# First attention: fp16 pairs for queries and keys, integer probabilities split by a view

## The diff under test

Queries, keys, their low parts and the subtracted maxima are held as fp16 instead of fp32r. The exponential gets a bias of log(2^25) and is written as a 32-bit integer. Its upper 16 bits, seen as an fp16 number, are the high part; one GpSimd operation scales its lower 16 bits (seen as uint16) by 2^-24 into an fp16 low part, in all steps. The values are scaled by 2^5, and a second copy of each head's values, scaled by 2^-16, goes with the low part; VectorE makes it once for a head. The bias of the values gets tensors of its own.

```diff
-        q_stack, k_stack = two("q_stack", N, F32R), two("k_stack", N, F32R)
-        q_row, k_low = two("q_row", N, F32R), two("k_low", N, F32R)
-        v_head = two("v_head", NT * VW, F16)
+        q_stack, k_stack = two("q_stack", N, F16), two("k_stack", N, F16)
+        q_row, k_low = two("q_row", N, F16), two("k_low", N, F16)
+        v_head, v_small = two("v_head", NT * VW, F16), two("v_small", NT * OW, F16)
...
-        prob, prob_low = sb("prob", PBUF * BLK), sb("prob_low", PBUF * BLK, F16)
+        prob, prob_low = sb("prob", PBUF * BLK, I32), sb("prob_low", PBUF * BLK, F16)
+        exponent = sb("exponent", 1)
...
-        prob_high = prob[:, :].bitcast(BF16).rearrange("p (n two) -> p n two", two=2)[:, :, 1]
+        prob_high = prob[:, :].bitcast(F16).rearrange("p (n two) -> p n two", two=2)[:, :, 1]
+        prob_rest = prob[:, :].bitcast(U16).rearrange("p (n two) -> p n two", two=2)[:, :, 0]
...
-            eng.tensor_tensor(blk(prob_low, k % PBUF), blk(prob, k % PBUF), blk(prob_high, k % PBUF),
-                              ALU.subtract).then_inc(done, 1)
...
-                    mm = pe.matmul(o, buf(prob_low, j), v[:, 0:OW], start=False, stop=(mt == NT - 1),
+                    mm = pe.matmul(o, buf(prob_low, j), v_rest, start=False, stop=(mt == NT - 1),
...
-                        act.activation(blk(prob, k % PBUF), bank(k % SB), ACT.Exp).then_inc(exp_done, 1)
+                        act.activation(blk(prob, k % PBUF), bank(k % SB), ACT.Exp, bias=exponent[:, :]).then_inc(exp_done, 1)
...
-                        if not lower_on_vector(k % NT):
-                            lower(pool, x, k, low_pool)
+                        ge(pool, exp_done, x.h * STEPS + (k + 1))
+                        ge(pool, pv_done, x.h * STEPS + before(k, PBUF))
+                        pool.tensor_scalar(blk(prob_low, k % PBUF), blk(prob_rest, k % PBUF), P_LOW, None,
+                                           ALU.mult).then_inc(low_done, 1)
...
+                            ge(dve, v_moved, x.g + 1)
+                            dve.tensor_scalar(v_small[nxt][:, :].rearrange("p (t w) -> p t w", w=OW), by_tile[:, :, 0:OW],
+                                              V_LOW_SCALE, None, ALU.mult).then_inc(v_scaled, 1)
-                    if x.main and lower_on_vector((k - 1) % NT):
-                        lower(dve, x, k - 1, low_vector)
```

More of the change, by code:

```diff
@@ L10 @@
+import math
 from contextlib import ExitStack
@@ L18 @@
 F16 = mybir.dt.float16
+I32, U16 = mybir.dt.int32, mybir.dt.uint16
 ALU = mybir.AluOpType
@@ L32 @@
 VW = 2 * HD + 1
+P_ONE = 2.0 ** 25
+P_LOW = 2.0 ** -24
+V_SCALE = 2.0 ** 5
+V_LOW_SCALE = 2.0 ** -16
 E0 = 8
@@ L584 @@
 MU = NT * NB
-ON_VECTOR = (2, 6, 10, 14)
-NV = len(ON_VECTOR)
 PROJ_AT = {0: 0, 1: 1, 2: 2, 3: 3}
@@ L624, in before @@
     return k - n + 1 if k >= n else next(j + 1 for j in range(-1, -STEPS, -1) if (j + STEPS) % n == k)
[L627 to L635, removed]
 def attention_of_first_block(nc, K):
@@ L652, in attention_of_first_block @@
         kq_cols = two("kq_cols", 2)
-        zeros = ctx.enter_context(nc.sbuf_tensor("zeros", [NT, P], F32))
+        zeros = ctx.enter_context(nc.sbuf_tensor("zeros", [NT, P], F16))
         wo = sb("a0_wo", D)
@@ L656, in attention_of_first_block @@
         maxima, top = sb("maxima", MU), sb("top", NT)
-        row = ctx.enter_context(nc.sbuf_tensor("minus_max", [NT // 2, 2 * P], F32R))
-        prob, prob_low = sb("prob", PBUF * BLK), sb("prob_low", PBUF * BLK, F16)
+        row = ctx.enter_context(nc.sbuf_tensor("minus_max", [NT // 2, 2 * P], F16))
+        prob, prob_low = sb("prob", PBUF * BLK, I32), sb("prob_low", PBUF * BLK, F16)
+        exponent = sb("exponent", 1)
         o_rz = two("o_rz", TPB)
@@ L661, in attention_of_first_block @@
         ctxT = sb("contextsT", BLK)
-        prob_high = prob[:, :].bitcast(BF16).rearrange("p (n two) -> p n two", two=2)[:, :, 1]
+        prob_high = prob[:, :].bitcast(F16).rearrange("p (n two) -> p n two", two=2)[:, :, 1]
+        prob_rest = prob[:, :].bitcast(U16).rearrange("p (n two) -> p n two", two=2)[:, :, 0]
         O = ps[:, O_BANK:O_BANK + 2, 0:TPB * OW].rearrange("p b (j w) -> p b j w", w=OW)
-        wv, v_bias, all_ones = ctxt[:, 0:H * HD], q_row[1][:, H * HD:2 * H * HD], q_row[1][:, 0:P]
-        v_bias_low, v32 = k_stack[1][0:1, 0:H * HD], prob
+        v_bias, all_ones = sb("v_bias", H * HD, F32R), sb("all_ones", P, F32R)
+        v_bias_low = ctx.enter_context(nc.sbuf_tensor("v_bias_low", [1, H * HD], F32R))
+        wv, v_bias, all_ones, v_bias_low, v32 = ctxt[:, 0:H * HD], v_bias[:, :], all_ones[:, :], v_bias_low[:, :], prob[:, :].bitcast(F32)
         bv = ctxt[0:1, H * HD:2 * H * HD]
@@ L673, in attention_of_first_block @@
         constants_set = sem("constants_set")
-        V_BIAS_SET, ZEROS_SET, K_ONES_SET, V_ONES_SET = 2, 3, 5, 6
+        V_BIAS_SET, ZEROS_SET, K_ONES_SET, V_ONES_SET, EXPONENT_SET = 2, 3, 5, 6, 7
         w_loaded = [sem(f"qk_w_loaded{s}") for s in range(2)]
@@ L684, in attention_of_first_block @@
         max_mm, max_taken, top_ready = sem("max_mm"), sem("max_taken"), sem("top_ready")
-        v_moved = sem("v_moved")
-        scored, exp_done, low_pool, low_vector, pv_done = (
-            sem(n) for n in ("scored", "exp_done", "low_pool", "low_vector", "pv_done"))
+        v_moved, v_scaled = sem("v_moved"), sem("v_scaled")
+        scored, exp_done, low_done, pv_done = (sem(n) for n in ("scored", "exp_done", "low_done", "pv_done"))
         o_rz_ready, ctx_ready = sem("o_rz_ready"), sem("ctx_ready")
@@ L735, in run @@
             body(Half(H // 2 - 1, 1, prep=False))
-        def lower(eng, x, k, done):
-            ge(eng, exp_done, x.h * STEPS + (k + 1))
-            ge(eng, pv_done, x.h * STEPS + before(k, PBUF))
-            eng.tensor_tensor(blk(prob_low, k % PBUF), blk(prob, k % PBUF), blk(prob_high, k % PBUF),
-                              ALU.subtract).then_inc(done, 1)
         def value(u, first):
@@ L768, in move @@
             def move(dst, src, done):
-                f32 = lambda a: a.bitcast(F32) if a.dtype == F32R else a
-                sp.dma_start(f32(dst), f32(src)).then_inc(done, 16)
+                sp.dma_start(dst, src).then_inc(done, 16)
             sp.dma_start(bv, K.a0_bv).then_inc(v_loaded, 16)
@@ L778, in _ @@
             sp.wait_ge(v_bias_step, 2)
-            move(v_bias[1:2, :], v_bias_low, v_bias_ready)
+            move(v_bias[1:2, :].bitcast(F32), v_bias_low.bitcast(F32), v_bias_ready)
             sp.wait_ge(constants_set, ZEROS_SET)
@@ L826, in pv @@
                 nb, mt = divmod(k, NT)
[L827 to L830, removed]
+                ge(pe, low_done, h * STEPS + (k + 1))
                 if mt == 0:
@@ L834, in pv @@
                     if nb == 0:
-                        ge(pe, v_moved, h + 1)
+                        ge(pe, v_scaled, h + 1)
                 at = k % PBUF * BLK
@@ L838, in pv @@
                 v = v_head[s][:, mt * VW:(mt + 1) * VW]
+                v_rest = v_small[s][:, mt * OW:(mt + 1) * OW]
                 for j in range(TPB):
@@ L988, in body @@
                         ge(act, v_low, u - PBUF + 1)
-                        act.activation(blk(v32, u % PBUF), bank(u % SB), ACT.Copy)
-                        act.activation(value(u, 0), by_head(bank(u % SB)), ACT.Copy).then_inc(v_high, 1)
+                        act.activation(blk(v32, u % PBUF), bank(u % SB), ACT.Copy, scale=V_SCALE)
+                        act.activation(value(u, 0), by_head(bank(u % SB)), ACT.Copy, scale=V_SCALE).then_inc(v_high, 1)
                 if not x.main:
+                    act.wait_ge(constants_set, EXPONENT_SET)
                     act.wait_ge(v_low, VALUE_UNITS)
@@ L1006, in _ @@
             for s in range(2):
-                pool.memset(k_low[s][HD:HD + 1, :].bitcast(F32), 1.0).then_inc(constants_set, 1)
+                pool.memset(k_low[s][HD:HD + 1, :], 1.0).then_inc(constants_set, 1)
             pool.wait_ge(constants_set, K_ONES_SET)
-            pool.memset(values[:, :, :, HD], 1.0).then_inc(constants_set, 1)
+            pool.memset(values[:, :, :, HD], V_SCALE).then_inc(constants_set, 1)
+            pool.wait_ge(constants_set, V_ONES_SET)
+            pool.memset(exponent[:, :], math.log(P_ONE)).then_inc(constants_set, 1)
             def body(x):
@@ L1019, in body @@
                     for k in range(STEPS):
-                        if not lower_on_vector(k % NT):
-                            lower(pool, x, k, low_pool)
-            run(pool, body)
+                        ge(pool, exp_done, x.h * STEPS + (k + 1))
+                        ge(pool, pv_done, x.h * STEPS + before(k, PBUF))
+                        pool.tensor_scalar(blk(prob_low, k % PBUF), blk(prob_rest, k % PBUF), P_LOW, None,
+                                           ALU.mult).then_inc(low_done, 1)
+            body(Half(0, 1, main=False))
+            for h in range(H):
+                body(Half(h // 2, h % 2, prep=h < H - 1))
```

(11 more changed lines are left out.)

## What the kernel has to compute

```python
B, N, _ = x.shape                                  # 1, 2048, 128; H = 16, HD = 64
Q = (x @ Wq.T + bq).reshape(B, N, H, HD)
K = (x @ Wk.T + bk).reshape(B, N, H, HD)
V = (x @ Wv.T + bv).reshape(B, N, H, HD)
scores = jnp.einsum('bnhd,bmhd->bhnm', Q, K) * (SCALE * adaptive_scale)[None, :, None, None]
w = jax.nn.softmax(scores, axis=-1)
attn = jnp.einsum('bhnm,bmhd->bnhd', w, V).reshape(B, N, H * HD)
y = x + (attn @ Wo.T + bo)                         # then a layer norm with gamma and beta
```

## The kernel as it stood

| | before |
|---|---|
| time, median of 3 | 1973.88 us |
| profiled execution, span | 1973.7 us |
| PE busy | 1797.3 us (91%) |
| DVE busy | 1483.2 us (75%) |
| POOL busy | 1190.1 us (60%) |
| ACT busy | 1040.5 us (53%) |
| subtractions for the low part, POOL (x768) | 879.3 us |
| the same on DVE (x256) | 234.4 us |
| maxima, DVE (x1024) | 685.6 us |
| exponentials, ACT (x1024) | 604.3 us |

### One profiled run, no edit

How to read it: one execution, slowest core, us unless ns; L and a number is a source line. 1 busy time by engine, 2 the same in 40 slices (tenths; PEclk the granted TensorE clock), 3 DMA queues, 4 the chain that set the end, 5 groups by cost and what they waited for, 6 DMA issues and landing times. The chain is left out here.

```text
span 1973.7 us, 50059 instructions
## 1 busy us (share of the span) xinstructions
PE 1797.3 (91%) x17669; PEld 1337.1 (68%) x17669; DVE 1483.2 (75%) x2424; ACT 1040.5 (53%) x1824; POOL 1190.1 (60%) x991
## 2 busy tenths in 40 slices
PE   4788977899999999999999999999999999498998
PEld 2566653567777767767776776776777677255886
DVE  5588886788888868868877886886888872653787
ACT  2477764545455445544544544454554456266554
POOL 0255534656567657757765775775776668022997
PEclk7799998999999999999999999999999999689999
DMA  1111102202022020210202102020120200101221
GB/s 56 55 65 65 53 1 58 45 2 46 2 47 45 4 48 2 46 30 21 46 3 48 32 17 48 2 46 9 42 46 2 46 2 2 34 0 53 88 88 51
DMA packets 36999, 68.91 MB, mean 35 GB/s; under 512 B 8570, under 2 KB 21506, under 8 KB 32515
## 3 DMA queue, kind: packets, MB, share of 16 engines
q1 hardware_dynamic: 36756, 65.64, 13.0%
HBM read 30.61 MB, written 1.19 MB: 16 GB/s over the span
## 5 line engine op out<-in xcount | busy, mean ns | idle before, releaser
L742 POOL TENSOR_TENSOR prob_low<-prob 128x512 f16<-128x512 f32 x768 | 879.3, 1160 | 425.6 <-ACT prob L979 399.5
L979 ACT ACTIVATE prob<-ps 128x512 f32<-128x512 f32 x1024 | 604.3, 598 | 628.8 <-PE ps L891 562.7
L1071 DVE TENSOR_REDUCE maxima<-ps 128x1 f32<-128x512 f32 x1024 | 685.6, 687 | 185.8 <-PE ps L916 182.2
L890 PE MATMUL ps<-q_stack,k_stack 128*128 128x512 f32 x1024 | 455.0, 444 | 18.2 <-issue 17.6
L916 PE MATMUL ps<-k_stack,q_row 65*128 65x512 f32 x1024 | 439.1, 433 | 30.2 <-DVE maxima L1071 29.3
L841 PEld LDWEIGHTS ps<-v_head,prob 128*128 128x128 bf16 x4096 | 375.4, 97 | 115.2 <-issue 61.8
L841 PE MATMUL ps<-v_head,prob 128*128 128x65 f16 x4096 | 435.2, 194 | 1.8 <-DVE prob_low L742 1.5
L843 PE MATMUL ps<-v_head,prob 128*128 128x64 f16 x4096 | 430.8, 195 | 0.0
L844 PE MATMUL ps<-v_head,prob_low 128*128 128x65 f16 x4096 | 429.1, 192 | 0.0
L891 PE MATMUL ps<-q_row,k_low 65*128 65x512 f32 x1024 | 407.4, 398 | 0.0
L843 PEld LDWEIGHTS ps<-v_head,prob 128*128 128x128 bf16 x4096 | 381.8, 98 | 10.9 <-issue 10.6
(11 more groups left out here) (232 smaller groups left out, 2151.2 us busy)
## 6 DMA issues: line engine op xcount, KB each, us to landing
f_weight<-combine SPq DMA_DIRECT2D x17, 1024.0 KB, 4.7
q_row<-k_stack SPq DMA_DIRECT2D x64, 128.0 KB, 2.3
k_stack<-k_stack SPq DMA_DIRECT2D x64, 128.0 KB, 2.3
k_low<-q_stack SPq DMA_DIRECT2D x16, 512.0 KB, 4.4
q_stack<-q_row SPq DMA_DIRECT2D x16, 512.0 KB, 4.4
f_w_raw<-in_f_w SPq DMA_DIRECT2D x16, 256.0 KB, 2.8
f_w_raw<-in_f_w SPq DMA_DIRECT2D x27, 128.0 KB, 2.1
x_in<-in_x SPq DMA_DIRECT2D x4, 256.0 KB, 3.8
```

What stands on the lines that cost most here:

```text
L742: eng.tensor_tensor(blk(prob_low, k % PBUF), blk(prob, k % PBUF), blk(prob_high, k % PBUF), ALU.subtract).then_inc(done, 1)
L890: pe.matmul(bank(k % SB), k_stack[cur][:, m], blk(q_stack[cur], nb), start=True, stop=False)
L979: act.activation(blk(prob, k % PBUF), bank(k % SB), ACT.Exp).then_inc(exp_done, 1)
L1071: dve.reduce_max(maxima[:, at:at + 1], bank(M_BANK + u % 2), AX_X).then_inc(max_taken, 1)
```

## On the chip

Run time went up by 11.4%.

The changed kernel took 2201.63 us (2201.09 to 2204.59, four runs) against 1973.29 us before: a ratio of 1.1143, 95% interval 1.1116 to 1.1169. It is 11.4% slower.

A forecast was written before the change was run, and what follows sets the result against it. TensorE was taken to bound the first attention, about 1,250 us of 1,974. Savings of 97 + 30 - 10, about 117 us, gave 1,857 us; predicted 1,860 us, range 1,815 to 1,925.

The forecast's parts named there:

- The step that failed: GpSimd's low part in the first attention: one-operand operation on all steps, estimated 0.6 to 0.9 us from a 0.61 us cast.
- The way to the slower side: GpSimd's conversion from strided 16-bit integers costs 1.35 us, sets the stage, about 2,080 us; 0.06 for slower.
- the 1,250 us put down for the stage: TensorE's time in the first attention before the change: about 1,250 us of 1,974, 1,024 steps in 512 pairs.
- the weight load at the switch: TensorE, from short fp16 matmuls to the first fp32r one: exposed load of about 0.1 us, some 0.07 saved a pair.
- What the maxima take back: VectorE's maxima: TensorE's waits for them grow only a little, though a faster TensorE meets them more often; 10 us lost.
- The 30 us for TensorE's wait for the low part: TensorE's wait for GpSimd's low part, 5.1 us in 100, mostly goes: up to 60 us, 30 counted.
- The forecast of 117 us less: Whole kernel: 97 + 30 - 10, about 117 us less, giving 1,857 us; 0.90 for faster.

The follow-up runs named there:

- fp16 pairs alone: The kernel before with queries, keys, their low parts and the maxima as fp16, probabilities and subtractions as before: 1902.72 us, ratio 0.9635.

## Afterwards

### Why the prediction was wrong

The main cause: GpSimd's scaling of a 128 x 512 block by a constant takes 1.505 us (1.46 us from start to start), and with 1,024 of them in a row GpSimd sets the length of the first attention, 1,526.5 us in place of 1,303. With the scaling replaced by a plain copy of 0.63 us into bfloat16, on the same engine and in the same steps (below: the version with copies), the kernel took 1838.5 us in place of 2201.6, and 6.7% less than the kernel before.

- **The step that failed: the price of GpSimd's new operation.** It was put at 0.6 to 0.9 us, from a cast of the same size at 0.61 us, on the ground that both have one operand. Measured: 1.505 us. With eight forms of the operation in turn in one kernel, every scaling by a constant took 1.49 to 1.53 us and both copies 0.61 us. Neither the integer type nor the reading of every second element mattered; what mattered was that it was a scaling and not a copy. The Trainium skill, in GPSIMD Engine Reference, section 4.1 Engine selection, says that GpSimd's one-input operations run at roughly line rate. The copies here fit that (0.61 us for 512 elements, where VectorE's cast of the same block took 0.58 us in the kernel before); the scalings (1.505 us, where VectorE took 0.576 us) do not, and the measurement decides.
- **What followed from it.** It was forecast that GpSimd stays off the path because its operation is shorter than the 1.1 us that TensorE needs for a step. At 1.46 us it is longer, and TensorE's weight loads waited 344.3 us for it. The way to the slower side was named rightly as GpSimd's conversion setting the stage, but at 1.35 us, for a cause that was not it (the strided 16-bit integers), and with a chance of 6% on all slower outcomes. One group of four casts, and no scaling by a constant anywhere on that engine, was too little for that confidence. The 2,080 us given for that way is also not what its terms add up to: 1,380 us in place of the 1,250 us put down for the stage make 2,104 us, and in place of the 1,303 us that the trace has from the first exponential to the last, 2,051 us.
- **The matmuls in fp16: right in mechanism, nearly right in size.** Forecast were 97 us from shorter distances and the weight load at the switch. (The long matmuls are 6 in a pair, 3,072 over 512 pairs, and not 6.1; the 0.12 us for them stays.) The starts did move from 0.23 to 0.22 us apart, the mean weight load of a score matmul fell from 190 to 97 ns, and with fp16 pairs alone on the kernel before TensorE's busy time fell by 94.4 us. The Trainium skill, in TensorE: Matmul & The Clock Gate, section Weight-path perf modes, has a fast weight load for 128 weights that are not fp32; these two means, the second about half of the first, agree with it.
- **What the maxima take back: the wrong way round.** 10 us were taken back because a faster TensorE, beside a VectorE without its subtractions, would meet VectorE's maxima more often. The version with copies is the one in which GpSimd is off the path as forecast, and in it the weight loads waited 63.8 us for the maxima, against 78.4 us before: less, not more. Where VectorE kept its subtractions, with fp16 pairs alone, this wait rose to 136.3 us, and the time fell by 71.7 us and not 97.
- **In the changed kernel the gain of fp16 was worth nothing.** With fp32r queries and keys put back into it, it took 2203.9 us in one run, within the spread of the changed kernel's own four. TensorE's matmuls waited 279.0 us for the low part with fp16 and 190.6 us with fp32r.
- **The 30 us for TensorE's wait for the low part: the wait went, but not by the move to GpSimd.** The forecast's "up to 60 us" came from 5.1 us in one stretch of 100; the whole trace before has 40.5 us. In the version with copies 2.6 us are left, but with fp16 pairs alone, the subtractions untouched, it was already down to 2.7 us (perhaps hidden behind the longer wait for the maxima, which no run tested). Between that version, at 1902.7 us, and the one with copies, at 1838.5, lie 64 us, and between the same two the wait for the maxima fell from 136.3 to 63.8 us, while VectorE lost 235.9 us of subtractions. So VectorE's relief is the likelier source of the gain than GpSimd's; the parts were not run one by one, and the slower exponential lies between the two as well.
- **The sum without the failed step.** The forecast of 117 us less is near the 134.6 us that the version with copies gained (1973.1 to 1838.5). Part of this is luck: the terms of 30 and 10 us stood for waits that moved otherwise.
- **What was not the cause.** The exponential with its bias and integer output went from 0.598 to 0.687 us, and ScalarE had 780 us of idle time ahead of the exponentials. With this exponential kept, the kernel took 1838.5 us with copies, and 1897.7 us with a quarter of the scalings moved to VectorE. TensorE's mean granted clock was 0.96 before and after.

Why a scaling costs GpSimd so much more than a copy stays open. Only multiplication by one constant, 2^-24, into fp16 was run; other one-operand arithmetic, other constants and other output types were not.

### What to carry to other kernels

Price an operation on GpSimd by a row of the same operation, and not by its number of operands: here a copy took 0.61 us, a subtraction of two tensors 1.07 to 1.16 us and a scaling by a constant 1.5 us on the same block. A constant factor on a matmul's operand can often go to the other operand, once for a head in place of once for a step, if the number formats have the range for it; here that, with the low part and the second copy of the values as bfloat16, was worth 363 us. When work is gathered on one engine, multiply its price by its count and set it beside the length of the stage, for every price that the rows leave possible. A quarter of the work back on an engine with room can be enough: with 256 of the 1,024 scalings on VectorE the kernel took 1897.7 us in place of 2201.6.

### What the runs showed of the hardware

- GpSimd's scaling by a constant takes the same 1.49 to 1.53 us from uint16 (packed or every second), fp16, int32 and float32, into fp16; a copy with conversion takes 0.61 us, and 0.63 us into bfloat16.
- The same scaling of every second uint16 took VectorE 0.576 us on the mean (147.5 us for 256). GpSimd's took 1.531 us in the same kernel, 2.7 times as long.
- GpSimd's subtraction of two tensors, on the same block, took 1.16 us in the kernel before and 1.07 us among the eight forms, where VectorE had no subtractions beside it. What makes the difference was not tested.
- Nine GpSimd operations of 1.505 us each by their mean took 13.14 us in all: in the profile consecutive ones overlap by 0.03 to 0.05 us, so that the product of count and mean (1,541 us) is above the busy time (1505.6 us).
- A 65- or 128-row weight load of 128 columns took 0.19 us with fp32r and 0.10 us with fp16, and 512-column matmuls started 0.23 and 0.22 us apart.
